# The recurrent cell stage of a fused two-layer network: its products handed to other engines and its unit preparation spread over the neighbouring unit

### What is the reference?

```python
# cell: 16 sequences x 4 blocks, a 32 x 32 state S each (n = 32)
def step(S, inp):
    logits_t, k_t, v_t, beta_t, q_t = inp
    _, idx = jax.lax.top_k(logits_t, TOP_K)
    mask = jnp.zeros_like(logits_t).at[rows, idx].set(1.0)
    sm = jax.nn.softmax(logits_t, axis=-1)
    uw = mask * sm
    uw = uw / (uw.sum(-1, keepdims=True) + 1e-08)
    kn = k_t / (jnp.linalg.norm(k_t, axis=-1, keepdims=True) + 1e-06)
    retrieved = jnp.einsum('bnij,bnj->bni', S, kn)
    delta = v_t - retrieved
    outer = delta[..., :, None] * kn[..., None, :]
    S_upd = jnp.tanh(beta_t[..., None] * S + outer)
    w = uw[..., None, None]
    S_new = (1.0 - w) * S + w * S_upd
    Sq = jnp.einsum('bnij,bj->bni', S_new, q_t)
    block_out = Sq * (Sq * jax.nn.sigmoid(Sq))
    out_t = jnp.einsum('bn,bnd->bd', sm, block_out)
    return (S_new, out_t)
# beside it, on (32, 256, 128) tokens, 16 heads of 8, 8 experts of 256, two used per token
x = x + attention(layernorm(x, ln1_w), c_attn_w, c_proj_w)
x = x + moe_mlp(layernorm(x, ln2_w), router_w, w1, w2)
```

### What was edited?

It rewrites the cell stage, and only that.

- `BS = beta * St` and `PQ = St * q` are computed on GpSimd. GpSimd also folds `PQ` from 32 columns to 4 (three additions of halves), and VectorE reduces four steps of that at once. The matmuls `sum_products` are gone.
- `US = (1 - w) * St` is computed on ScalarE. The update on VectorE becomes `tanh * w + US`; ScalarE no longer scales the tanh.
- Outer product and tanh live in PSUM (`ZP`, two banks), and so do the normalised keys (`KNP`).
- `prep` is gone: its parts run on GpSimd, VectorE and ScalarE in steps 8 to 13 of the unit before, with two sets of buffers. The outputs of a unit (`block_outputs`, `add_ffn`) run on GpSimd in steps 1 and 2 of the unit after. The layer norms' subtraction and multiplication move from VectorE to GpSimd.
- Attention has two banks for scores (three before) and one for transposes (two before); its row sums come from a column of ones in the values (9 columns a head for 8) and no more from ScalarE's accumulator. The experts' hidden layer has two banks (four before).

```diff
+            def scaled_state(T, p, st):
+                pool.wait_ge(sig["s_upd"], 2 * T + 2)
+                G.tensor_tensor(v3(BS), v3(St), bj(BT[p][:, st, :]), ALU.mult).then_inc(sig["bs_ready"], 1)
+
+            def queried(ch, T, g, p, st):
+                q = RB[p][:, st, 3 * NS:4 * NS]
...
+                G.tensor_tensor(v3(PQ), v3(St), bi(q), ALU.mult).then_inc(sig["pq_done"], 1)
+                pool.wait_ge(sig["pq_done"], 1 + T + 1)
+                pq = v3(PQ)
+                ch.then(G.tensor_tensor(pq[:, :, 0:16], pq[:, :, 0:16], pq[:, :, 16:32], ALU.add))
+                ch.then(G.tensor_tensor(pq[:, :, 0:8], pq[:, :, 0:8], pq[:, :, 8:16], ALU.add))
+                if st % 4 == 0:
+                    pool.wait_ge(sig["sq_free"], g + 1)
+                G.tensor_tensor(SQ4[:, st // 4 % 2, st % 4, :, :], pq[:, :, 0:4], pq[:, :, 4:8], ALU.add)\
+                    .then_inc(sig["sq_parts"], 1)
+
+            def unit(u, p, first, last, ch):
+                n, o = u + 1, 1 - p
+                for st in range(STEPS):
+                    T = u * STEPS + st
...
+                    scaled_state(T, p, st)
+                    if st > 0:
+                        queried(ch, T - 1, u * 4 + (st - 1) // 4, p, st - 1)
...
+                    if st == 1 and not first:
+                        add_ffn(u - 1)
+                    if st == 2 and not first:
+                        block_outputs(ch, u - 1, o)
+                    if st == 9:
+                        normalize(ch, sig["h_var"], u + 1, XN2, u, sig["h_xn"])
+                    if st == 12:
+                        gate_ties(ch, u)
+                    if not last:
+                        if st == 8:
+                            square_keys(n, o, None if first else u)
+                            center_logits(n, o)
+                        if st == 10:
+                            rank_ties(ch, n)
+                            softmax_scale(n, o)
+                        if st == 11:
+                            own_weights(ch, n, o)
+                        if st == 12:
+                            keep_factor(n, o)
+                            normalize(ch, sig["f_var"], n + 1, XNT[:, :, :], n, sig["f_xn"])
+                        if st == 13:
+                            key_norms(ch, n, o)
...
+            def kept_state(T, p, st):
+                act.wait_ge(sig["s_upd"], 2 * T + 2)
+                nc.scalar.activation(US, St, ACT.Copy, scale=SMS[p][:, 6, st:st + 1]).then_inc(sig["u_ready"], 1)
...
-                        nc.scalar.activation(rows(TH, h), rows(ZB, h), ACT.Tanh).then_inc(sig["th_done"], 1)
-                    for h in range(2):
-                        act.wait_ge(sig["th_done"], 2 * (u * STEPS + st) + h + 1)
-                        nc.scalar.activation(rows(TH, h), rows(TH, h), ACT.Copy,
-                                             scale=SM16[:, 4, st:st + 1]).then_inc(sig["w_ready"], 1)
+                        nc.scalar.activation(ZH[h][:, :], ZH[h][:, :], ACT.Tanh).then_inc(sig["th_done"], 1)
...
+            def scan_step(ch, u, p, first, last, st):
+                g = u * STEPS + st
+                beside(ch, u, p, first, last, st, "A")
+                dve.wait_ge(sig["s_upd"], 2 * g + 2)
+                m = ch.mark(V.tensor_tensor(v3(PRD), v3(St), bi(KNP[:, st, :]), ALU.mult))
+                beside(ch, u, p, first, last, st, "B")
+                ch.reach(m)
+                m = ch.mark(V.tensor_reduce(ZH[0][:, 0:NS], v3(PRD), AX, ALU.add))
+                beside(ch, u, p, first, last, st, "C")
+                ch.reach(m)
+                ch.then(V.tensor_tensor(DEL, RB[p][:, st, NS:2 * NS], ZH[0][:, 0:NS], ALU.subtract))
+                m = ch.mark(V.tensor_tensor(v3(ZP), bj(DEL), bi(KNP[:, st, :]), ALU.mult))
+                beside(ch, u, p, first, last, st, "D")
+                ch.reach(m)
+                dve.wait_ge(sig["bs_ready"], g + 1)
+                for h in range(2):
+                    V.tensor_tensor(ZH[h][:, :], ZH[h][:, :], rows(BS, h), ALU.add).then_inc(sig["z_ready"], 1)
+                beside(ch, u, p, first, last, st, "E")
+                dve.wait_ge(sig["u_ready"], g + 1)
+                dve.wait_ge(sig["pq_done"], 1 + g)
+                for h in range(2):
+                    dve.wait_ge(sig["th_done"], 2 * g + h + 1)
+                    V.scalar_tensor_tensor(rows(St, h), ZH[h][:, :], SMS[p][:, 4, st:st + 1], rows(US, h),
+                                           ALU.mult, ALU.add).then_inc(sig["s_upd"], 1)
...
+                for s in range(N_SCORE):
+                    if s + 1 < N_SCORE:
+                        scores(u, s + 1)
+                    if s >= 1:
+                        values(u, s - 1)
...
+                    transposes(u, s)
```

More of the change, by code:

```diff
@@ new lines, in build @@
+        BT = tuple(HTf[:, 2112 + 512 * k:2624 + 512 * k].rearrange("p (s i) -> p s i", i=NS) for k in range(2))
+        Y = HTf[:, 3136:3648].rearrange("p (b q d) -> p b q d", b=UB, q=2)
+        XN2 = HTf[:, 3136:3648].rearrange("p (n d) -> p n d", d=D)
+        SM64 = HTf[:, 3648:3904].rearrange("p (k s n) -> p k s n", k=4, n=NB)
+        SM16 = sb("SM16", [P, 8, STEPS])
+        SMS = (SM16[:, :, :], HTf[:, 3904:4032].rearrange("p (k s) -> p k s", k=8))
+        W2f = W2[:, :, :].rearrange("p n d -> p (n d)")
@@ L296, in t3 @@
+        DEL = NSC[:, 0, :]
+        KSQ = TB[:, :].rearrange("p (s j) -> p s j", j=NS)
+        SG = CMP[:, :, :].rearrange("p k n -> p (k n)")
+        A0, A1, A2, A3, A4 = (PB[k] for k in range(5))
+        ZP = PZ[:, :]
+        ZH = (PB[5], PB[6])
+        KNP = PB[7][:, :].rearrange("p (s j) -> p s j", j=NS)
+        TILE_STEP = 3
+        N_SCORE = 24
+        PAIRS = {12: 0, 13: 1, 15: 2, 16: 3, 18: 4, 19: 5, 21: 6, 22: 7}
         def t3(ap):
@@ L310, in bj, with b4, b16, tile_of @@
             return ap.unsqueeze(2).to_broadcast([P, NS, NS])
+        def b4(ap):
+            return ap.unsqueeze(2).to_broadcast([P, STEPS, NB])
+        def b16(ap):
+            return ap.unsqueeze(2).to_broadcast([P, STEPS, NS])
         def tilef(buf, u, i):
             return buf[:, bass.ds(u * TILES + i, 1), :].rearrange("p n d -> p (n d)")
+        def tile_of(s):
+            c, j = s // 3, s % 3
+            return c // 4, c % 4, j
+        def heads_of(s):
+            j = s % 3
+            return tuple(range(4)) if j == 0 else (2 * j - 2, 2 * j - 1)
+        hot = CST[:, C_HOT:C_HOT + NB].unsqueeze(1).to_broadcast([P, STEPS, NB])
+        low4 = CST[:, C_LT4:C_LT4 + NB * NB].unsqueeze(1).to_broadcast([P, STEPS, NB * NB])
+        low8 = CST[:, C_LT8:C_LT8 + E * E].unsqueeze(1).to_broadcast([P, TILES, E * E])
+        cmp4 = tuple(CMP[:, k, :].rearrange("p (n e f) -> p n e f", n=STEPS, e=NB) for k in range(2))
+        cmp8 = tuple(CMP[:, k, :].rearrange("p (n e f) -> p n e f", n=TILES, e=E) for k in range(2))
+        def both_units(eng, unit):
+            unit(0, 0, True, False)
+            with eng.Fori(0, UNITS // 2 - 1) as v:
+                unit(v * 2 + 1, 1, False, False)
+                unit(v * 2 + 2, 0, False, False)
+            unit(UNITS - 1, 1, False, True)
         def cell_sync(sp):
@@ L322, in cell_pool @@
         def cell_pool(pool):
[L323 to L330, removed]
+            G = nc.gpsimd
@@ new lines, in square_keys @@
+            def square_keys(n, p, outputs):
+                pool.wait_ge(sig["p_copied"], (n + 1) * (STEPS // 2))
+                if outputs is not None:
+                    pool.wait_ge(sig["co_ready"], outputs)
+                k = RB[p][:, :, 0:NS]
+                G.tensor_tensor(KSQ, k, k, ALU.mult).then_inc(sig["p_ksq"], 1)
+                beta = RB[p][:, :, 2 * NS:3 * NS]
+                G.tensor_tensor(beta, beta, CST[:, C_BB:C_BB + NS].unsqueeze(1).to_broadcast([P, STEPS, NS]),
+                                ALU.add).then_inc(sig["p_b"], 1)
@@ new lines, in cell_pool @@
+            ch = Chain(pool, pool_chain)
+            square_keys(0, 0, None)
+            center_logits(0, 0)
+            key_norms(ch, 0, 0)
+            rank_ties(ch, 0)
+            softmax_scale(0, 0)
+            own_weights(ch, 0, 0)
+            keep_factor(0, 0)
+            normalize(ch, sig["f_var"], 1, XNT[:, :, :], 0, sig["f_xn"])
+            unit(0, 0, True, False, ch)
+            base = ch.n
+            with pool.Fori(0, UNITS // 2 - 1) as v:
+                ch = Chain(pool, pool_chain, base + v * PER_POOL)
+                unit(v * 2 + 1, 1, False, False, ch)
+                unit(v * 2 + 2, 0, False, False, ch)
+                assert ch.n == PER_POOL, ch.n
@@ new lines, in exponentials @@
+            def exponentials(u, first, s):
+                k = s % 2
+                act.wait_ge(sig["f_m"], u * N_SCORE + s + 1)
+                if s < 2 and not first:
+                    act.wait_ge(sig["m_y"], u * E - 1)
+                heads = heads_of(s)
+                w = 512 // len(heads)
```

(278 more changed lines are left out.)

738 lines of the change are left out of this document (286 added, 452 removed).

### What did one profiled run look like?

The page is one execution under the profiler, slowest core; times in us unless marked ns, Lnnn a source line. Parts: engine busy times, 40 slices in busy tenths (PEclk is TensorE's granted clock), DMA queues, the critical chain, the costliest instruction groups (busy, mean ns, idle before and its releaser), DMA issues.

```text
span 4724.5 us, 67499 instructions
## 1 busy us (share of the span) xinstructions
PE 3970.4 (84%) x23076; PEld 3095.3 (66%) x23076; DVE 3490.1 (74%) x6414; ACT 2147.9 (45%) x4922; POOL 123.1 (3%) x85
## 2 busy tenths in 40 slices
PE   4337999999989798887979879797988979888797
PEld 1115777777768576766867667586766757676675
DVE  8993222222238988888898898988889898898885
ACT  2222444444445454454545545454444545455452
POOL 0000000000000000000000000000000000000000
PEclk7668999999987887778777786877778777787777
DMA  2000000000000000000000000000000000000001
GB/s 64 0 0 18 0 0 0 0 0 0 0 18 1 1 1 1 1 1 1 1 1 1 1 2 1 1 1 1 1 1 1 1 1 1 1 1 1 1 1 36
DMA packets 13719, 20.08 MB, mean 4 GB/s; under 512 B 920, under 2 KB 10816, under 8 KB 12864
## 3 DMA queue, kind: packets, MB, share of 16 engines
q1 hardware_dynamic: 13376, 15.91, 1.1%
HBM read 11.72 MB, written 4.19 MB: 3 GB/s over the span
## 4 chain that ended last, share of the span: by engine, by line
issue 41%; PE 38%; DVE 18%; ACT 2%; POOL 2%; DVEq 0%; DMA 0%; POOLq 0%; SPq 0%; ACTq 0%
PE PB L557 10%; PE PB L489 6%; PE PB L516 6%; PE PB L500 5%; DVE NSC L783 3%; PE PB L512 3%; PE PB L482 3%; DVE SC L764 2%; DVE SC L803 2%; DVE SC L795 2%; PE PB L485 1%; DVE SC L780 1%; PE PB L576 1%; DVE RX L834 1%; POOL SM L325 1%
## 5 line engine op out<-in xcount | busy, mean ns | idle before, releaser
L557 PE MATMUL PB<-SC,CST 128*128 128x128 f32 x4096 | 750.2, 359 | 78.1 <-DVE SC L764 78.1
L557 PEld LDWEIGHTS PB<-SC,CST 128*128 128x128 f32 x4096 | 709.1, 268 | 135.6 <-issue 74.3
L1332 DVE SCALAR_TENSOR_TENSOR X<-PB,GATE,X 128x128 f32 (+1 forms) x512 | 144.2, 345 | 628.2 <-PE PB L1123 628.2
L1017 ACT ACTIVATE HT<-PB,CST 128x512 f32<-128x512 f32 x512 | 347.1, 689 | 498.9 <-PE PB L1088 497.2
L1123 PEld LDWEIGHTS PB<-W,HT 128*128 128x128 f32 x4096 | 478.9, 194 | 40.6 <-issue 38.3
L355 ACT ACTIVATE W<-PB,NM 128x128 f32<-128x128 f32 (+1 forms) x1024 | 418.0, 422 | 159.7 <-DVE NM L809 159.4
L365 ACT ACTIVATE W<-PB 128x512 f32<-128x512 f32 x384 | 229.9, 603 | 562.3 <-PE PB L516 328.9
L1123 PE MATMUL PB<-W,HT 128*128 128x128 f32 x4096 | 483.6, 278 | 0.0
L1088 PE MATMUL PB<-SC,W 128*128 128x512 f32 x1024 | 461.4, 596 | 0.0
L447 ACT ACTIVATE SC<-SC 128x512 f32<-128x512 f32 x512 | 301.3, 629 | 285.2 <-DVE SC L795 285.2
L576 PE MATMUL PB<-W,HT 128*128 128x128 f32 x2048 | 297.7, 307 | 113.0 <-DVE RX L834 98.5
(11 more groups left out here) (261 smaller groups left out, 5900.9 us busy)
## 6 DMA issues: line engine op xcount, KB each, us to landing
W<-in_W SPq DMA_DIRECT2D x2, 2048.0 KB
out<-X SPq DMA_DIRECT2D x16, 256.0 KB, 2.3
W<-in_W1b SPq DMA_DIRECT2D x1, 1024.0 KB
W<-in_W2b SPq DMA_DIRECT2D x1, 1024.0 KB
X<-in_x SPq DMA_DIRECT2D x1, 512.0 KB, 4.6
WC<-in_WC SPq DMA_DIRECT2D x1, 264.0 KB
WA<-in_WA SPq DMA_DIRECT2D x1, 256.0 KB, 2.6
CST<-in_CST SPq DMA_DIRECT2D x1, 234.5 KB, 2.9
```

Source lines behind the costliest of these rows:

```text
L557: last = nc.tensor.matmul(PB[7][:, (k % 2) * P:(k % 2 + 1) * P].rearrange("p (i l) -> p i l", l=4), ident, pq[:, :, 4 * m:4 * m + 4], star ...
L1017: nc.scalar.activation(HT[:, e % 2, c * TOK:(c + 1) * TOK], PB[c][:, :], ACT.Relu, bias=CST[:, C_B1 + k:C_B1 + k + 1]).then_inc(sig["b_h"], 1)
```

### How long did it take before?

| | |
|---|---|
| median of 3 runs | 4705.91 us (4702.62 to 4751.12) |
| span of the profiled execution | 4724.5 us |
| PE busy | 3970.4 us (84%) |
| DVE busy | 3490.1 us (74%) |
| ACT busy | 2147.9 us (45%) |
| POOL busy | 123.1 us (3%) |

### Faster or slower?

Slower: a run takes 4.0% more time than it did.

The kernel after took 4911.58 us, median of 4 runs (4902.89 to 4928.25), against 4714.99 us of the kernel before in 4 runs: a ratio of 1.0404, interval 1.0358 to 1.045. It is slower by 4%; the forecast was 14% faster.

What follows compares the result with a forecast made beforehand. VectorE's chain was taken to set the pace: 129 us of work plus 28 idle make 157 us per unit, 44 less, 700 us in 16 units, giving 4005; plus 45 for GpSimd, 4050 us, range 3880 to 4330.

Steps and rivals of the forecast that it cites:

- the wait of VectorE for TensorE: Cell stage: VectorE, idle 24 us per unit before the change, was forecast to idle 28.
- 129 us of work: Cell stage: VectorE's remaining work per unit, from 176.9 us busy, after the products and about 9 us more leave.
- 28 us of idle time: VectorE's idle time per unit, up from 24, for a tanh no longer covered and engines coupled by two score banks.
- the 29.7 us of summing matmuls: Attention half: TensorE work that the change removes, from 106.92 us busy of 108.
- 77 us for the attention half: TensorE time left for 8 attention steps after the summing matmuls go, 9.7 us each.
- the 45 us that the forecast had set aside for GpSimd: Cell stage: added to 4005 us for steps in which GpSimd comes last.
- the same 9.7: Attention half: forecast TensorE time per step, in us, 77 us over 8 steps.
- That tighter coupling by banks would cost: Two score banks couple engines more tightly; with the uncovered tanh, the reason for 28 us VectorE idle instead of 24.
- What leaves VectorE: Per unit: products of 19.5 + 19.5 us, and about 9 us of preparation, layer norms and outputs.
- The two products: Query and beta products removed from VectorE, 19.5 + 19.5 us per unit.
- The block between units: Between units: 9.4 us in which VectorE's chain stands still, forecast to disappear.
- The strongest counter-case named: GpSimd four times slower per element or contending: 14 us a step, 240 per unit, kernel 5300 us; slower overall 0.06.

### Why was the prediction wrong?

**The direction was wrong: forecast 4050 us, measured 4912.** The step that failed was the wait of VectorE for TensorE. The forecast let VectorE set the pace of a unit, with 129 us of work and 28 us of idle time. Idle time could stay so short only because TensorE, after the 29.7 us of summing matmuls were subtracted, was left with 77 us for the attention half, the first 8 of a unit's 16 steps, 9.7 each, as if the rest kept its price. But what is left does not keep it: without the summing matmuls the granted clock of the attention half is 0.50, the 1.2 GHz level, where it was 0.75, and TensorE bounds that half. A step has at least 15.5 us (three tiles of 5.18), the half took 128.84 us against 94.63 before, and VectorE waited 59.3 us per unit for scores, where it had waited 10.3.

**The main cause, shown from both sides.** With 8 identity matmuls of 128 columns per attention step added to the kernel after, whose results are overwritten at once, it took 4586 us in place of 4912: more work on the busiest engine, 326 us less time, clock 0.78. With 7 of 8 summing matmuls taken out of the kernel before and nothing else changed, that one took 5002 us in place of 4726, at a clock of 0.52. So the removal of the sums from TensorE is what turned the change into a loss: with half as many matmuls put back the changed kernel is 3% faster than the kernel before. Why the work that remains does not hold the clock, though it keeps TensorE as busy, no run shows.

**How much of the error it carries.** In one unit of the kernel after VectorE worked 145.7 us and idled 67.9 (213.57 in all), against 129 and 28 in the forecast's sum. Idle time was thus 40 us larger than forecast and work 17; over 16 units that is about 640 and 270 us. Less the 45 us that the forecast had set aside for GpSimd, this is close to the 862 us between forecast and time. What a full clock would give back can only be estimated: adding 8 and adding 24 matmuls a step, at clocks of 1.00 and 0.96, give 9.7 us a step for the attention's own work. Eight such steps are 78 us, about 50 less than measured, some 800 us over 16 units. No run had that clock without paying for added matmuls; measured are the 326 us. That the forecast had the same 9.7 is partly chance, since it came from a stretch at a clock of 0.70, a mixture of both levels, and from the work of the kernel before.

**That tighter coupling by banks would cost.** The forecast set 4 us of idle time per unit aside for it, and as the main cause, in place of the clock, the coupling is ruled out by the runs. With the two banks, 8 added matmuls a step and the clock at 1.00, TensorE was busy 34.00 of 34.02 us in three steps: nothing waits on a bank there. And the kernel before slowed down with its three banks when the sums went. A small cost of the banks, at full clock and without added matmuls, was not measured.

**What leaves VectorE.** The two products (39 us per unit) went as forecast. The whole saving was 34 us and not 48 (busy 179.75 to 145.68 us in a unit). About 6 of the missing 14 us are four small operations that last longer beside GpSimd, told below. The rest is a mixture of two measures: the forecast subtracted durations from a busy time, but VectorE's instructions overlap in the profile. Their durations in a unit add up to 200.7 us before and 157.3 after, 43.4 less, while the time in which at least one runs fell by only 34.1. None of it sets the time of the attention half, where VectorE is busy 68.50 of 128.84 us.

**The block between units.** The forecast took the 9.4 us in which the chain stood still between units as gone, and they are: the time from the product of step 15 to the next unit's first shrank from 30.7 to 11.2 us. The second stretch of a unit, with the experts, took 84.73 us for 110.12. This gain of 25.4 us is smaller than the loss of 34.2 in the attention half.

**That GpSimd might be too slow or in the way.** The strongest counter-case named, a GpSimd four times slower per element or in contention with VectorE's reads, with 14 us a step, did not come. A step costs it 1.91 + 2.35 + 1.28 + 0.73 + 0.45 = 6.7 us, and it idles 1286.8 us in all until the state is updated. Set aside for steps in which it comes last were 45 us; VectorE waits 44 us for it in the stage (36.6 and 7.4). Contention did come, but at small operations alone, with 5.9 us per unit (last section). The Trainium skill ("GPSIMD Engine Reference", reconciling with measured numbers) gives 1.96 times VectorE's time for a float32 addition; here the products take 1.57 to 1.93 times (1,913 and 2,354 ns against 1,217 to 1,222 for 1,024 elements), and an addition of 512 elements 1.86 times (1,279 against 687). The slowdown came by a way the forecast had not named at all, though the trace of the kernel before held the hint: a granted clock of 0.70 in the very half where TensorE was busy 106.92 of 108 us. The forecast did not use this clock anywhere in its sum.

### What carries over to other kernels?

Before taking work off a TensorE that is the limit, read its granted clock in that stretch: if it swings between the two levels, the time of the rest is not what the rows say minus the removed part, and the work removed may be what holds the clock up. A cheap probe is to add matmuls whose results are overwritten; if the kernel gets faster and the granted clock rises with it, as here from 0.50 to 0.78, the clock was holding it back. When a forecast subtracts durations from a busy time, mind that instructions of one engine overlap in the profile. And a chain of waits that runs through an engine is no proof against it: look at what that engine itself waits for.

### What did the runs show of the hardware?

**The clock does not follow the busy share of the profile.** In the kernel after, TensorE was busy in all of 100 us of an attention half, and the clock stayed at 0.50:

```profile
2960.00:3060.00 100.00, 100.00 (x464) 73.81 (x463) 49.35 (x66) 41.36 (x92) 43.56 (x33) 0.50 0.00 1
```

With 8 identity matmuls a step beside the same work it was 0.78 over the half, with 24 it was 0.96. The Trainium skill ("TensorE: Matmul & The Clock Gate", what's actually happening) says that "the default state is throttled, and activity releases the throttle", and describes activity as how busy the engine has been. That added work releases it agrees with these runs; that a busy engine has the higher clock does not, if busy is read from the profile.

**Small VectorE operations that last as long as GpSimd's beside them.** Two operations of the unit's preparation, in the kernel after and over the cell stage (mean ns in front of the second bar):

```profile
L973 DVE SCALAR_TENSOR_TENSOR HT<-HT 128x64 f32<-128x64 f32 x15 | 24.1, 1608 | 2.1 <-DVE HT L970 1.9
L976 DVE TENSOR_SCALAR HT<-HT 128x16 f32<-128x16 f32 x8 | 15.7, 1958 | 0.3
```

and the same two in the kernel before:

```profile
L730 DVE SCALAR_TENSOR_TENSOR WA<-WA 128x64 f32<-128x64 f32 x15 | 3.3, 219 | 0.0
L737 DVE TENSOR_SCALAR SM<-SM 128x16 f32<-128x16 f32 x15 | 2.6, 173 | 0.0
```

The timeline of the kernel after shows how one ends with GpSimd's operation:

```profile
3097.37 2.34 POOL L468 TENSOR_TENSOR SC<-SC,HT 128x1024 f32<-128x1024 f32 x1
...
3097.78 1.96 DVE L976 TENSOR_SCALAR SM<-SM 128x16 f32<-128x16 f32 x1
3099.77 0.25 DVE L977 RECIPROCAL SM<-SM 128x16 f32<-128x16 f32 x1
```

GpSimd's product ends at 3099.71 us, VectorE's 16-element operation at 3099.74. With the two comparisons of logits (2,063 to 2,072 and 1,490 to 1,492 ns, where they took 409 and 395) this makes 5.9 us per unit. They lie in the stretch with the experts, where VectorE is busy 77.17 of 84.73 us, so by estimate they may cost up to some 90 us in all; no run measured it. The large products of the step are not held: their second operand, the keys, lies in PSUM, and they take 1,217 ns beside a busy GpSimd. This agrees with the Trainium skill ("SBUF — State Buffer", SBUF: two separate sides), by which a GpSimd operation that reads SBUF and a VectorE operation with two SBUF inputs, or a GpSimd operation and a VectorE operation in a mode that uses two ports, shut each other out. Whether the 16-element operation, which has one input, ran in such a mode no run shows. No run took GpSimd away at this place, so the cause is read from the trace alone.
